# Latent attention on eight cores: narrow first-pass tiles of two and four heads in one bank, and a new order of the ring items

## The chip, the cores and the metric

One Trainium2 chip, all 8 cores, each with a whole program of its own and no traffic between them. The time is that of the slowest core, in microseconds (us) on the device.

## What is computed

The program is a chain of attention and feed-forward layers. The change touches the second one, an attention with a compressed query and a compressed key, 16 heads over 512 positions, three branches that are added with gates:

```
nq  = _rms(x @ w_cq, g_qnorm);  ckv = _rms(x @ w_ckv, g_kvnorm)
q   = [nq @ w_dq_nope, rope(nq @ w_dq_rope)]            # 16 heads, 32 + 64 wide
k1  = [ckv @ w_dk_nope, rope(x @ w_krope) / 16]         # latent branch
ks  = [.., rope(..)] of (the 32 selected positions @ w_selk)
kw  = [.., rope(..)] of (x @ w_wink)                    # window branch
a1  = _attn(q, k1, v1, causal=True)
a2  = _attn(q, ks, vs, causal=False)
a3  = _attn(q, kw, vw, causal=True)
out = (g0 * a1 + g1 * a2 + g2 * a3) @ w_proj
```

`_attn` is a softmax over scores of q and k, scaled by 96 ** -0.5, times v.

## The kernel before

`mla_heads` (L1415) works through eight **quads** (`QUADS`): four groups `g` of four heads, for each the latent branch (quads 0, 2, 4, 6) and then the window branch (1, 3, 5, 7). Each causal softmax takes two passes over the scores.

The **first pass** finds the row maxima in bf16. For head `j` and query tile `i` (128 queries), TensorE multiplies the queries with the (i + 1) x 128 keys that they may see (L1549), adds a mask to the last 128 columns with a matmul of the identity (L1551), and VectorE reduces the bank to one negative maximum per query (L1805, into `NM`). There are 16 such tiles a quad, items `("max", n, j, i)`, head after head, each head from the widest tile (512 columns) to the narrowest (128).

The **second pass** computes the scores of keys against queries, in fp32, four heads side by side in banks 0 to 3, in three units (`scores(n, u, parts)`, L1593): parts 0 to 2 are the 96 dimensions in three pieces of 32, part 3 adds the maxima. They come from the item `("turn", n)` (L1556), which turns `NM` into a row, and from its copy on ScalarE into `AUG` (L1685). ScalarE takes the exponentials (L1719), GpSimd cuts the triangle above the diagonal (`cut`, L1882), and `values` (L1610) multiplies them with the values (bank 4) and with ones (bank 5) for the sums. `invert` (L1819, L1822) and `turn_back` (L1827, L1832) on VectorE make the reciprocals of the sums.

Banks 6 and 7 are a **ring** for all else, the **items**: the maxima; the projections of the next group, `q` and `win` with three parts each and `latent` (L1521 to L1525); `ks`, the selected keys (L1529); `pick_scores` (L1564), `turn_picked` (L1569) and `picked` (L1573), which are the selected branch; and three kinds that come once. Item m uses bank 6 + m % 2, and TensorE may fill it only when the reader of item m - 2 has signalled (`wait_taken` in `put`). VectorE reads the maxima, parts 0 and 1 of the projections (two products each, L1764 and L1765), `ks` and `pick_scores`; ScalarE reads the others. `ks` is given free by its third VectorE instruction (L1774), and three more (L1777, L1779, L1785) follow it.

The order is written out by hand: nine places a quad (`GAPS`, `gaps_of`) between the blocks of scores and values. During quad n, the maxima of quad n + 1 and the projections of the next group are put into them. Each engine walks through the same lists in the same order. The three parts of `q` or `win` go through a stage in bf16 (`cast`, L1711), and SyncE copies them into the layout of the first pass, three DMAs a head (L1487), which the maxima of that head wait for. At the end of the stage the four groups are multiplied with the output matrix (L1655, L1661).

In `put`, a maximum before the change:

```
pe.matmul(bank[:, 0:(i + 1) * P], first_q(g)[:, j, i * P:(i + 1) * P], first_k(n)[:, j, 0:(i + 1) * P], ...)
mm = pe.matmul(bank[:, i * P:(i + 1) * P], m.identb[:], m.mask_qk[:], start=False, stop=True, ...)
```

Of the kernel before, what the change touches and what calls it, by code (L numbers as in the profile page):

```python
# [26 lines left out]
ALU = mybir.AluOpType  # L27
# [1121 lines left out]
FIRST_TILES = [3, 2, 1, 0]  # L1149
GAPS = 9  # L1150
MAXES_IN_GAP = {LATENT: [0, 1, 2, 2, 3, 2, 1, 3, 2], WINDOW: [0, 1, 2, 2, 2, 2, 2, 2, 3]}


def maxima(n):

    return [("max", n, j, i) for j in range(4) for i in FIRST_TILES] if n < len(QUADS) else []


def gaps_of(n):

    g, x = QUADS[n]
    gaps = [[] for _ in range(GAPS)]
    gaps[0].append(("turn", n))
    if g + 1 < NG and x == LATENT:
        for gap, item in ((1, ("q", g + 1, 0)), (2, ("q", g + 1, 1)), (3, ("q", g + 1, 2)), (1, ("latent", g + 1))):
            gaps[gap].append(item)
    elif g + 1 < NG:
        for gap, item in ((1, ("win", g + 1, 0)), (2, ("win", g + 1, 1)), (3, ("win", g + 1, 2)), (7, ("ks", g + 1))):
            gaps[gap].append(item)
    if n == 0:  # L1170
        for gap, item in ((1, ("window_values", 2)), (5, ("vs",)), (6, ("window_values", 3))):
            gaps[gap].append(item)
    if x == LATENT:
        gaps[5].append(("pick_scores", g))
    else:
        gaps[6].append(("turn_picked", g))
        gaps[8].append(("picked", g))
    rest = maxima(n + 1)
    for gap, count in zip(gaps, MAXES_IN_GAP[x]):
        now, rest = rest[:count], rest[count:]  # L1180
        gap[:] = now + gap if ("pick_scores", g) in gap else now[:1] + gap + now[1:]
    return gaps
# [232 lines left out]
def mla_heads(nc, m, mw):  # L1415
# [3 lines left out]
    with ExitStack() as ctx:  # L1419
# [48 lines left out]
        def last_max(n):  # L1468
            return ("max", n, 3, FIRST_TILES[-1])
# [3 lines left out]
        with nc.Block() as block:  # L1473
# [34 lines left out]
            def _(pe):  # L1508
# [5 lines left out]
                def put(item):  # L1514
# [25 lines left out]
                    elif kind == "max":  # L1540
                        _, n, j, i = item
                        g, x = QUADS[n]
                        if i == FIRST_TILES[0]:
# [3 lines left out]
                            else:  # L1547
                                pe.wait_ge(moved("win", j), 16 * 3 * (g + 1))
                        pe.matmul(bank[:, 0:(i + 1) * P], first_q(g)[:, j, i * P:(i + 1) * P], first_k(n)[:, j, 0:(i + 1) * P],  # L1549
                                  start=True, stop=False, skip_group_check=True)  # L1550
# [116 lines left out]
            def _(act):  # L1667
# [67 lines left out]
                for n, (g, x) in enumerate(QUADS):  # L1735
# [7 lines left out]
                    if g + 1 < NG:  # L1743
                        cast(n + 2)
# [9 lines left out]
            def _(dve):  # L1754
# [90 lines left out]
                for n, (g, x) in enumerate(QUADS):  # L1845
# [5 lines left out]
                    if n:  # L1851
                        invert(n - 1)
                        turn_back(n - 1)
# [883 lines left out]
```

## Time and profile before

| | us |
|---|---|
| median of 3 runs (687.68 to 688.25) | 687.78 |
| the profiled execution | 693.67 |
| its span, core 5 | 691.7 |
| spans of the eight cores | 674.6 to 691.7 |
| TensorE busy, core 5 | 566.9 (82%) |
| VectorE busy | 373.5 (54%) |
| ScalarE busy | 285.6 (41%) |
| GpSimd busy | 103.6 (15%) |
| the stage of the change, first item to last matmul of L1661 | 194.6 to 432 |

All times of the trace are us from the start of the span of core 5. PE is TensorE's matmuls and PEld its weight loads, DVE is VectorE, ACT is ScalarE, POOL is GpSimd, SP is SyncE. The ends of matmuls are modelled, so that two matmuls that follow each other without a wait overlap in the rows. The granted clock is given as a share of 2.4 GHz. An fp32 matmul is two instructions in the trace.

### The profile page before, as it was taken

How to read it: one execution, taken by the hardware profiler on the slowest of the kernel's cores; microseconds unless marked ns; L12 is line 12 of the kernel's file. 1: busy time of each engine (PE TensorE's matmuls, PEld its weight loads, DVE VectorE, ACT ScalarE, POOL GpSimd, SP SyncE). 2: the span in 40 equal slices, each digit the busy share in tenths (PEclk: the TensorE clock that was granted, in tenths of full speed). 3: DMA queues.
4: the chain of work that ended last, by engine and by line, in shares of the span. 5: the costliest groups of instructions: out<-in, count | busy, mean ns of one | idle time of the engine just before them, and what ended most of it. 6: DMA issues, size and time to landing. Idle time of an engine off the chain costs nothing. (4 is left out here: it accounts for less than half of the span.)

```text
span 691.7 us, 11872 instructions; the slowest of 8 cores (674.6 to 691.7 us)
## 1 busy us (share of the span) xinstructions
PE 566.9 (82%) x4529; PEld 339.2 (49%) x4529; DVE 373.5 (54%) x971; ACT 285.6 (41%) x542; POOL 103.6 (15%) x113
## 2 busy tenths in 40 slices
PE   6878688897788998998999898558879775799973
PEld 3766354554442433444444355434545444566753
DVE  3667667353755445455446441767733367533346
ACT  2314777552631333423424322277756342254421
POOL 2024001100411222312223311400110000000000
PEclk9996999998797998999999999899999976688885
DMA  9300000002002002000000000000000001100000
GB/s 261 119 1 1 0 2 1 1 1 76 0 20 72 24 9 62 9 23 24 10 24 20 6 1 1 1 0 3 1 1 1 0 1 61 50 2 1 1 0 8
DMA packets 7513, 15.61 MB, mean 23 GB/s; under 512 B 1953, under 2 KB 6433, under 8 KB 7202
## 3 DMA queue, kind: packets, MB, share of 16 engines
q1 hardware_dynamic: 7458, 14.86, 7.1%
q8 instruction: 36, 0.59, 0.4%
q14 instruction: 19, 0.16, 0.1%
HBM read 11.05 MB, written 0.13 MB: 16 GB/s over the span
## 5 line engine op out<-in xcount | busy, mean ns | idle before, releaser
L1805 DVE TENSOR_REDUCE NM<-bank 128x1 bf16<-128x512 f32 (+3 forms) x128 | 60.4, 491 | 83.1 <-PE bank L1551 82.0
L911 DVE TENSOR_REDUCE Qp<-bank 128x1 bf16<-128x128 f32 (+3 forms) x128 | 55.2, 484 | 27.2 <-PE bank L488 26.6
L811 ACT ACTIVATE big<-bank 128x512 f32<-128x512 f32 (+1 forms) x96 | 47.5, 530 | 7.2 <-PE bank L497 6.4
L486 PE MATMUL bank<-Q,QB 128*128 128x128 bf16 (+3 forms) x128 | 34.8, 319 | 7.0 <-DVE Qp L911 5.3
L1719 ACT ACTIVATE probs<-bank 128x1024 f32<-128x1024 f32 x32 | 31.1, 1025 | 21.7 <-PE bank L1593 21.7
L495 PE MATMUL bank<-QB,Q 128*128 128x512 bf16 (+3 forms) x128 | 31.6, 299 | 7.3 <-ACT big L811 7.2
L452 PE MATMUL bank<-X,tables_sb 128*128 128x128 f32 x180 | 25.2, 302 | 4.7 <-PEq L628 1.8
L1551 PE MATMUL bank<-maskqkb,identb 128*128 128x128 bf16 x128 | 28.9, 229 | 0.0
L446 ACT ACT_TABLE_LOAD x17 | 21.8, 1283 | 16.6 <-PEq L161 9.7
L1882 POOL TENSOR_SCALAR_AFFINE_SELECT probs<-probs 128x512 f32<-128x512 f32 x24 | 16.1, 685 | 78.9 <-ACT probs L1719 78.9
L2348 PE MATMUL bank<-probs,PT 128*64 128x128 f32 (+1 forms) x128 | 27.1, 373 | 0.9 <-ACT Q L2397 0.6
L488 PE MATMUL bank<-maskqkb,identb 128*128 128x128 bf16 x128 | 27.7, 229 | 0.0
L1048 ACT ACTIVATE big<-bank 128x512 f32<-128x512 f32 x30 | 16.9, 596 | 26.0 <-PE bank L998 26.0
L452 PEld LDWEIGHTS bank<-X,tables_sb 128*128 128x128 f32 x180 | 23.9, 214 | 6.2 <-issue 5.7
L2351 PE MATMUL bank<-probs,big 128*64 128x128 f32 (+1 forms) x128 | 26.9, 374 | 0.0
L1593 PE MATMUL bank<-Q 32*128 32x512 f32 (+3 forms) x256 | 26.0, 523 | 0.6 <-ACT probs L1719 0.5
L426 POOL COPY A<-g16b 128x512 f32<-128x512 f32 x9 | 5.5, 610 | 139.4 <-DVE g16b L420 139.4
L1549 PE MATMUL bank<-K1B,QB 96*128 96x512 bf16 (+1 forms) x64 | 20.2, 331 | 7.0 <-DVE NM L1805 4.0
L497 PE MATMUL bank<-maskkqb,identb 128*128 128x128 bf16 x128 | 24.5, 219 | 0.0
L495 PEld LDWEIGHTS bank<-QB,Q 128*128 128x128 bf16 x128 | 12.4, 97 | 23.7 <-issue 14.3
L2348 PEld LDWEIGHTS bank<-probs,PT 128*64 128x64 f32 x128 | 18.1, 156 | 9.9 <-issue 5.6
L1593 PE MATMUL bank<-Q,Qp 32*128 32x512 f32 (+3 forms) x256 | 21.8, 452 | 0.8 <-ACT probs L1719 0.8
(436 smaller groups left out, 1315.7 us busy)
## 6 DMA issues: line engine op xcount, KB each, us to landing
weights_sb<-weights SPq DMA_DIRECT2D x1, 4942.0 KB, 22.2
big<-s_weights SPq DMA_DIRECT2D x1, 1856.0 KB, 8.6
QB<-Kp SPq DMA_DIRECT2D x48, 32.0 KB, 1.9
KWB<-Kp SPq DMA_DIRECT2D x48, 32.0 KB, 1.9
big<-m_weights SPq DMA_DIRECT2D x1, 1280.0 KB, 6.5
big<-m_weights SPq DMA_DIRECT2D x2, 640.0 KB, 4.1
tables_sb<-tables SPq DMA_DIRECT2D x1, 665.0 KB, 8.0
K1B<-Kp SPq DMA_DIRECT2D x16, 32.0 KB, 1.9
```

What stands on the lines that cost most here:

```text
L452: pe.matmul(bank[:, 0:P], m.ident, m.X[:, 0, :], start=True, stop=True)
L486: pe.matmul(bank[:, 0:(i + 1) * P], q[:, i * P:(i + 1) * P], k[:, 0:(i + 1) * P], start=True, stop=False, skip_group_check=True)
L488: pe.matmul(bank[:, i * P:(i + 1) * P], m.identb[:], m.mask_qk[:], start=False, stop=True, skip_group_check=True).then_inc(done, 1)
L495: pe.matmul(bank[:, at:at + WIDTH[kt]], k[:, kt * P:(kt + 1) * P], q[:, kt * P:SEQ], start=(n == 0), stop=False, skip_group_check=True)
L811: act.activation(probs[:, n % 6, UNIT_AT[u]:UNIT_AT[u] + unit_cols(u)], m.ps[2 + (3 * n + u) % 2][:, 0:unit_cols(u)], ACT.Exp, scale=scale ...
L911: dve.tensor_reduce(q_parts[:, 8 * (n // 2) + 2 * i + n % 2, MAX_COL:MAX_COL + 1], max_bank(m, 4 * n + i)[:, 0:(i + 1) * P], AX.X, ALU.max ...
L1551: mm = pe.matmul(bank[:, i * P:(i + 1) * P], m.identb[:], m.mask_qk[:], start=False, stop=True, skip_group_check=True)
L1593: mm = pe.matmul(m.ps[j][:, at:at + WIDTH[kt]], keys, queries, start=(part == 0 and at_piece == 0), stop=(part == 3), skip_group_check=True)
L1719: act.activation(m.probs[u][:, j:j + 2, 0:cols], X[:, j:j + 2, 0:cols], ACT.Exp, scale=scale).then_inc(s["probs"], 1)
L1805: done = dve.tensor_reduce(m.NM[:, i, 32 * j:32 * j + 1], bank[:, 0:(i + 1) * P], AX.X, ALU.max, negate=True)
L2348: pe.matmul(m.ps[4][r, cols], b.v[g % 2][:, kt, r], p, start=(kt == 0), stop=(kt == NT - 1), skip_group_check=True)
L2351: mm = pe.matmul(m.ps[5][r, cols], m.pick8[:, (8 - g) % 8:(8 - g) % 8 + 64], p, start=(kt == 0 and g == 0), stop=(kt == NT - 1 and g == PA ...
```

## The change

Three things are changed, in `mla_heads` and the tables ahead of it.

First, narrow tiles share. The tiles of 512 and of 384 columns stay single (four each); those of 256 columns come two heads to a bank, and those of 128 columns four heads to a bank. Each head still has its own matmul, but one mask matmul, with the mask repeated over the heads, and one reduction serve the whole bank. A quad has 11 such items instead of 16, in the order of `FIRST_PASS`: the widest tiles of all heads first.

Second, a quad has eight places instead of nine, most with two items, and the blocks between them are cut anew: parts 0 and 1 of the first unit stand ahead of place 0, part 2 behind it, and the third unit is one block.

Third, `picked`, `turn_picked`, `ks` and the projections take other places; with them, `cast` goes ahead of the exponentials of the second unit in window quads, and `invert` ahead of the items of place 3.

```diff
-FIRST_TILES = [3, 2, 1, 0]
-GAPS = 9
-MAXES_IN_GAP = {LATENT: [0, 1, 2, 2, 3, 2, 1, 3, 2], WINDOW: [0, 1, 2, 2, 2, 2, 2, 2, 3]}
+GAPS = 8
+FIRST_PASS = [(3, (j,)) for j in range(4)] + [(2, (j,)) for j in range(4)] + [(1, (0, 1)), (1, (2, 3)), (0, (0, 1, 2, 3))]
+MAX = ("max",)
...
+    if x == LATENT:
+        plan = [[("turn", n), ("q", g + 1, 0)], [MAX, ("q", g + 1, 1)], [MAX, ("latent", g + 1)], [MAX, ("q", g + 1, 2)],
+                [MAX, MAX], [MAX, ("pick_scores", g)], [MAX, MAX], [MAX, MAX, MAX]]
+    else:
+        plan = [[("turn", n), ("win", g + 1, 0)], [MAX, ("win", g + 1, 1)], [MAX, ("win", g + 1, 2)], [MAX, ("turn_picked", g)],
+                [MAX, MAX], [MAX, ("picked", g)], [MAX, MAX, MAX], [("ks", g + 1), MAX, MAX]]
     if n == 0:
...
+        for gap, item in ((3, ("window_values", 2)), (4, ("window_values", 3)), (6, ("vs",))):
+            plan[gap].append(item)
...
@@ put, in TensorE's program
+                        cols = (i + 1) * P
+                        tiles = bank[:, 0:cols * len(heads)].rearrange("p (j c) -> p j c", c=cols)
+                        for at, j in enumerate(heads):
+                            pe.matmul(tiles[:, at, :], first_q(g)[:, j, i * P:(i + 1) * P], first_k(n)[:, j, 0:cols],
+                                      start=(at == 0), stop=False, skip_group_check=True)
+                        mm = pe.matmul(tiles[:, :, i * P:cols], m.identb[:],
+                                       m.mask_qk[:].unsqueeze(1).to_broadcast([P, len(heads), P]), start=False, stop=True,
                                        skip_group_check=True)
...
@@ the quad in TensorE's program
-                    scores(n, 0, [0])
+                    scores(n, 0, [0, 1])
                     fill(0)
-                    scores(n, 0, [1, 2])
+                    scores(n, 0, [2])
                     fill(1)
...
                     values(n, 0, [0], [5], True)
                     fill(5)
-                    scores(n, 2, [0, 1])
+                    scores(n, 2, [0, 1, 2, 3])
                     fill(6)
-                    scores(n, 2, [2, 3])
                     values(n, 1, [1], [4, 5], False)
                     fill(7)
-                    fill(8)
@@ ScalarE
                     take_all(gaps[2] + gaps[3])
+                    if g + 1 < NG and x == WINDOW:
+                        cast(n + 2)
                     exponentials(n, 1)
-                    if g + 1 < NG:
+                    if g + 1 < NG and x == LATENT:
                         cast(n + 2)
-                    take_all(gaps[4] + gaps[5] + gaps[6])
+                    take_all(gaps[4] + gaps[5])
                     exponentials(n, 2)
-                    take_all(gaps[7] + gaps[8])
+                    take_all(gaps[6] + gaps[7])
@@ VectorE
+                        _, _, i, heads = item
+                        tiles = bank[:, 0:(i + 1) * P * len(heads)].rearrange("p (j c) -> p j c", j=len(heads))
+                        to = m.NM[:, i, :].rearrange("p (j r) -> p j r", r=32)[:, heads[0]:heads[-1] + 1, 0]
+                        done = dve.tensor_reduce(to, tiles, AX.X, ALU.max, negate=True)
...
-                    take_all(gaps[1])
+                    take_all(gaps[0] + gaps[1])
                     if x == WINDOW:
                         scale_picked(g)
-                    take_all(gaps[2] + gaps[3])
+                    take_all(gaps[2])
                     if n:
                         invert(n - 1)
+                    take_all(gaps[3])
+                    if n:
                         turn_back(n - 1)
```

Three places of TensorE's order, before and after. In the changed kernel the line numbers are a few lower: L1545 and L1547 are a maximum and its mask, L1590 is scores, L1607 values, L1521 `ks`, L1561 `pick_scores`, L1566 `turn_picked`, L1570 `picked`.

The end of quad 5, a window quad, before (from the values to the last maximum; L1529 is `ks`, L1573 `picked`):

```order
L1610 MATMUL bank<-probs,PT 32x384 x4
L1610 MATMUL bank<-probs,ones 32x384 x4
L1549 MATMUL bank<-K1B,QB 128x128
L1551 MATMUL bank<-maskqkb,identb 128x128
L1529 MATMUL bank<-probs,big 128x32 x3
L1549 MATMUL bank<-K1B,QB 128x512
L1551 MATMUL bank<-maskqkb,identb 128x128
L1549 MATMUL bank<-K1B,QB 128x384
L1551 MATMUL bank<-maskqkb,identb 128x128
L1573 MATMUL bank<-Y,big 128x512
L1549 MATMUL bank<-K1B,QB 128x256
L1551 MATMUL bank<-maskqkb,identb 128x128
```

and the same end now:

```order
L1545 MATMUL bank<-K1B,QB 128x384
L1547 MATMUL bank<-maskqkb,identb 128x128
L1545 MATMUL bank<-K1B,QB 128x256 x2
L1547 MATMUL bank<-maskqkb,identb 128x2x128
L1607 MATMUL bank<-probs,PT 32x384 x4
L1607 MATMUL bank<-probs,ones 32x384 x4
L1521 MATMUL bank<-probs,big 128x32 x3
L1545 MATMUL bank<-K1B,QB 128x256 x2
L1547 MATMUL bank<-maskqkb,identb 128x2x128
L1545 MATMUL bank<-K1B,QB 128x128 x4
L1547 MATMUL bank<-maskqkb,identb 128x512
L1590 MATMUL bank<-Q 128x512 x8
```

`picked` no longer stands there, `ks` is followed by two maxima, and two parts of the next quad's scores come before its `turn`.

The middle of quad 4, a latent quad, before (from the first values to the scores of the third unit; L1564 is `pick_scores`):

```order
L1610 MATMUL bank<-probs,ones 32x512 x4
L1549 MATMUL bank<-KWB,QB 128x512
L1551 MATMUL bank<-maskqkb,identb 128x128
L1549 MATMUL bank<-KWB,QB 128x384
L1551 MATMUL bank<-maskqkb,identb 128x128
L1564 MATMUL bank<-probs,Q 128x128 x12
L1593 MATMUL bank<-Q 128x256 x8
```

and now:

```order
L1607 MATMUL bank<-probs,ones 32x512 x4
L1545 MATMUL bank<-KWB,QB 128x384
L1547 MATMUL bank<-maskqkb,identb 128x128
L1561 MATMUL bank<-probs,Q 128x128 x12
L1590 MATMUL bank<-Q 128x256 x8
L1590 MATMUL bank<-Q,K 128x256 x4
L1590 MATMUL bank<-AUG,onesb 128x256 x4
```

One maximum instead of two stands between the values and `pick_scores`, and the scores of the third unit are no longer parted by one.

The end of quad 7, the last, before:

```order
L1593 MATMUL bank<-Q,Qp 128x256 x8
L1569 MATMUL bank<-tables_sb,big 128x128 x4
L1593 MATMUL bank<-Q,Qp 128x256 x4
L1593 MATMUL bank<-AUG,onesb 128x256 x4
L1610 MATMUL bank<-probs,PT 32x384 x4
L1610 MATMUL bank<-probs,ones 32x384 x4
L1573 MATMUL bank<-Y,big 128x512
L1610 MATMUL bank<-probs,PT 32x128 x4
```

and now:

```order
L1607 MATMUL bank<-probs,PT 32x512 x4
L1607 MATMUL bank<-probs,ones 32x512 x4
L1570 MATMUL bank<-Y,big 128x512
L1590 MATMUL bank<-Q,Qp 128x256 x12
L1590 MATMUL bank<-AUG,onesb 128x256 x4
L1607 MATMUL bank<-probs,PT 32x384 x4
L1607 MATMUL bank<-probs,ones 32x384 x4
L1607 MATMUL bank<-probs,PT 32x128 x4
```

`picked` comes before the scores of the third unit, `turn_picked` still earlier, and nothing but values stands behind these scores.

## Rows read from the trace of the kernel before

**Rows 1.** The cores: span and mean granted clock.
```profile
core 4: 690.3 us, clock 0.894
core 5: 691.7 us, clock 0.894
```

**Rows 2.** Busy time by window, core 5, one row a quad, quads 0 to 7.
```profile
core 5: us, PE busy (x) PEld busy (x) DVE busy (x) ACT busy (x) POOL busy (x), PEclk, DMA share, GB/s
218.30:248.60 30.30, 27.53 (x222) 12.81 (x218) 12.10 (x23) 10.41 (x15) 4.98 (x6) 0.97 0.14 41
248.60:276.80 28.20, 25.34 (x234) 11.12 (x230) 14.75 (x33) 9.21 (x13) 7.84 (x8) 0.90 0.14 39
276.80:304.00 27.20, 25.44 (x248) 12.62 (x244) 13.36 (x26) 9.54 (x14) 7.47 (x8) 0.98 0.08 21
304.00:330.70 26.70, 23.85 (x234) 10.60 (x231) 14.76 (x33) 9.21 (x13) 7.84 (x8) 0.97 0.06 16
330.70:358.30 27.60, 25.83 (x249) 12.82 (x246) 13.36 (x26) 9.53 (x14) 7.47 (x8) 0.96 0.08 20
358.30:384.30 26.00, 23.15 (x235) 10.58 (x232) 14.76 (x33) 9.21 (x13) 7.20 (x8) 1.00 0.06 17
384.30:407.40 23.10, 21.22 (x241) 11.04 (x238) 11.42 (x24) 6.55 (x9) 5.61 (x8) 1.00 0.01 1
407.40:426.50 19.10, 16.23 (x214) 7.67 (x210) 2.98 (x6) 7.20 (x10) 4.97 (x6) 0.96 0.01 2
sum 208.20, PE 188.59 PEld 89.26 DVE 97.50 ACT 70.87 POOL 53.37; mean PE 23.57 PEld 11.16 DVE 12.19 ACT 8.86 POOL 6.67
```

**Rows 3.** Waits of TensorE, 218.3 to 426: total us, times, longest.
```profile
PE bank L1549 <- DVE NM L1805: 5.1, 14, 0.5
...
PE bank L1610 <- POOL big L1882: 2.1, 1, 2.1
```

**Rows 4.** Timeline of TensorE, end of quad 5: start, length, instruction, idle before.
```profile
379.59 0.34 PE L1549 MATMUL bank<-K1B,QB 96*128 96x384 bf16 x1 [0.27 <-DVE KS L1774]
...
381.18 1.12 PE L1573 MATMUL bank<-Y,big 128*128 128x512 f32 x2 [1.20 <-DVE NM L1805]
...
382.99 0.23 PE L1549 MATMUL bank<-K1B,QB 96*128 96x128 bf16 x1 [0.51 <-ACT big L1696]
383.05 0.22 PE L1551 MATMUL bank<-maskqkb,identb 128*128 128x128 bf16 x1
383.20 1.14 PE L1593 MATMUL bank<-Q 32*128 32x512 f32 x8
```

**Rows 5.** Timeline of TensorE, quad 4: a mask matmul and the next item.
```profile
355.23 0.22 PE L1551 MATMUL bank<-maskqkb,identb 128*128 128x128 bf16 x1
355.29 0.38 PE L1549 MATMUL bank<-KWB,QB 96*128 96x512 bf16 x1
```

**Rows 6.** Groups of VectorE by shape, 218 to 426: the widest and narrowest reductions.
```profile
L1805 DVE TENSOR_REDUCE NM<-bank 128x1 bf16<-128x512 f32 x28 | 19.4, 693 | 38.4 <-PE bank L1551 38.4
...
L1805 DVE TENSOR_REDUCE NM<-bank 128x1 bf16<-128x128 f32 x28 | 8.2, 294 | 25.4 <-PE bank L1551 25.2
```

**Rows 7.** Opening: SyncE's copies, time to landing, TensorE's second, fourth and last item.
```profile
202.63 7.31 SPq L1487 DMA_DIRECT2D QB<-Kp  x12
...
QB<-Kp SPq DMA_DIRECT2D x48, 32.0 KB, 1.9
...
207.84 0.34 PE L1549 MATMUL bank<-K1B,QB 96*128 96x384 bf16 x1 [0.65 <-ACT Kp L1677]
...
208.89 0.23 PE L1549 MATMUL bank<-K1B,QB 96*128 96x128 bf16 x1 [0.49 <-DVE NM L1805]
...
216.06 0.31 PE L1551 MATMUL bank<-maskqkb,identb 128*128 128x128 bf16 x1
```

**Rows 8.** Timelines, quad 1: a projection on TensorE and its second product on VectorE.
```profile
251.19 1.08 PE L1523 MATMUL bank<-YT,big 128*128 128x512 f32 x2
...
252.91 0.68 DVE L1765 TENSOR_TENSOR big<-bank,tables_sb 128x512 f32<-128x512 f32 x1
```

**Rows 9.** Timeline of TensorE, from quad 1 to quad 2: a block of scores.
```profile
274.80 2.09 PE L1593 MATMUL bank<-Q 32*128 32x512 f32 x8
```

More of the change, by code:

```diff
@@ L1148 @@
 QUADS = [(g, x) for g in range(NG) for x in (LATENT, WINDOW)]
-FIRST_TILES = [3, 2, 1, 0]
-GAPS = 9
-MAXES_IN_GAP = {LATENT: [0, 1, 2, 2, 3, 2, 1, 3, 2], WINDOW: [0, 1, 2, 2, 2, 2, 2, 2, 3]}
+GAPS = 8
+FIRST_PASS = [(3, (j,)) for j in range(4)] + [(2, (j,)) for j in range(4)] + [(1, (0, 1)), (1, (2, 3)), (0, (0, 1, 2, 3))]
+MAX = ("max",)
 def maxima(n):
-    return [("max", n, j, i) for j in range(4) for i in FIRST_TILES] if n < len(QUADS) else []
+    return [("max", n, i, heads) for i, heads in FIRST_PASS] if n < len(QUADS) else []
@@ L1159, in gaps_of @@
 def gaps_of(n):
     g, x = QUADS[n]
[L1162 to L1169, printed above, removed]
-    if n == 0:
-        for gap, item in ((1, ("window_values", 2)), (5, ("vs",)), (6, ("window_values", 3))):
-            gaps[gap].append(item)
@@ L1173, in gaps_of @@
[L1173 to L1182, printed above, removed]
+    if x == LATENT:
[4 more added lines that the diff above has]
+                [MAX, MAX], [MAX, ("picked", g)], [MAX, MAX, MAX], [("ks", g + 1), MAX, MAX]]
@@ L1185 @@
+    if n == 0:
+        for gap, item in ((3, ("window_values", 2)), (4, ("window_values", 3)), (6, ("vs",))):
+            plan[gap].append(item)
+    rest = iter(maxima(n + 1))
+    gaps = [[next(rest, None) if item == MAX else item for item in gap] for gap in plan]
+    new = ("q", "win", "latent", "ks")
+    return [[item for item in gap if item and not (item[0] in new and item[1] == NG)] for gap in gaps]
 OPENING = [("q", 0, 0), ("q", 0, 1), ("q", 0, 2), ("latent", 0), ("pick",), ("ks", 0), ("window_values", 0),
@@ L1468, in last_max @@
         def last_max(n):
[L1469 removed]
+            return ("max", n, 0, (0, 1, 2, 3))
         picked = m.picked_probs.rearrange("p (n k) -> p n k", k=KEEP)
@@ L1540, in put @@
                     elif kind == "max":
-                        _, n, j, i = item
+                        _, n, i, heads = item
                         g, x = QUADS[n]
-                        if i == FIRST_TILES[0]:
+                        if i == NT - 1:
+                            j = heads[0]
                             pe.wait_ge(moved("q", j), 16 * 3 * (g + 1))
@@ L1548, in put @@
                                 pe.wait_ge(moved("win", j), 16 * 3 * (g + 1))
-                        pe.matmul(bank[:, 0:(i + 1) * P], first_q(g)[:, j, i * P:(i + 1) * P], first_k(n)[:, j, 0:(i + 1) * P],
-                                  start=True, stop=False, skip_group_check=True)
-                        mm = pe.matmul(bank[:, i * P:(i + 1) * P], m.identb[:], m.mask_qk[:], start=False, stop=True,
+                        cols = (i + 1) * P
[5 more added lines that the diff above has]
+                                       m.mask_qk[:].unsqueeze(1).to_broadcast([P, len(heads), P]), start=False, stop=True,
                                        skip_group_check=True)
```

6 lines of the change are left out of this document (1 added, 5 removed).

## The prediction

> **What bounds the kernel now.** I read the cores first: core 5 is the slowest at 691.7 us, core 4 is 1.4 us shorter [rows 1]. The change touches one stage alone, the 16 heads of the latent attention, from 206 to 433 us of core 5. The busy shares by quad come next [rows 2]: over the eight quads TensorE works 188.59 of 208.20 us, no other engine over half. It is the bound here, and a gain is only what fills its 19.6 us of idle, shortens its work or raises its clock. The waits of TensorE name who leaves it idle [rows 3]: most often the VectorE reductions (`NM`) that must empty one of the two ring banks before TensorE may fill it again.
>
> The timeline places the waits. A window quad stands still at the end, where the chain of the selected keys (L1770 to L1785) holds VectorE up [rows 4]: 0.27, 1.20 and 0.51 us; the three others of that quad are 0.21, 0.20 and 0.46. A latent quad has 0.20, 0.48, 0.56, 0.28, 0.12 and 0.11. The printed idle is short of the loss: a mask matmul is drawn 0.22 long, yet the next bf16 matmul starts 0.06 after its start when nothing holds it [rows 5]. The ends are modelled; after an fp32 matmul the overlap is smaller, so I add 0.13 a wait. A window quad then loses 2.85 + 6 x 0.13 = 3.6 us, a latent one 1.76 + 0.78 = 2.5 [rows 2]. Quad 0 (2.77 idle, nine waits) loses 3.9, quad 6 (1.88, seven) 2.8, quad 7 (2.87, three) 3.3. Together 26.
>
> **The change part by part.**
>
> *Narrow tiles share a bank.* Of 16 items a quad, 11 are left. The multiplied columns are the same: the four matmuls of 256 columns and four of 128 stay, and five mask matmuls less are replaced by broader ones over the same 16 x 128 columns. TensorE saves nothing here. VectorE reads the same columns with five instructions less; by 693 ns for 512 columns against 294 for 128 [rows 6], one instruction costs 160 ns beside 1.04 a column, of which some 80 ns overlap with its neighbour, so 0.4 us a quad. VectorE is busy 14.8 of 26 us: hidden. What counts is that a bank is now asked for five times less, and that no reduction is shorter than 0.55 us, so that one covers the filling of the other bank.
>
> *Every place has at most two items, mostly, and a place is followed by at least 0.9 us of other matmuls.* An item waits for the reader of the item two before it. With a wide item the round trip (fill, reduction, release) is 1.05 us [rows 7]. So an item that is first or second in its place finds its bank free wherever a block of scores, values or projections lies between. I went through the new order with the durations of the old trace, and three kinds of waits stay:
> - the second projection of a quad needs the bank of the first, whose two VectorE products end 2.40 us after the projection begins [rows 8]; TensorE gets there after 2.28 (projection 1.0, scores 1.0, item 0.28). With the release: 0.2 us.
> - where three maxima stand together (last place of a latent quad, last but one of a window quad) the third waits 1.05 less 0.46 for two fills: 0.6 us.
> - the last maximum of a window quad needs the bank of `ks`, released by L1774: as now, 0.27 + 0.13 = 0.4 us [rows 4].
> The 1.20 and 0.51 us go, for `picked` now stands before the scores of the third unit and `ks` has nothing behind it but two maxima and two parts of the next scores (2 us), which cover the chain. The 0.20 us for L1819 go too, since `invert` now runs one place earlier. Window quads lose 1.2 instead of 3.6 (three of them: -7.2), latent ones 0.8 instead of 2.5 (two: -3.5). Quad 0: its exponentials have one projection less over them (a 0.5 us longer wait) and the places with a third item cost 1.3; 3.2 instead of 3.9 (-0.7). Quad 6: 1.1 instead of 2.8 (-1.7).
>
> *Last quad.* `picked` stood behind the scores, so that its copy (L1696) and the addition on GpSimd (L1900) held up the last cut, and TensorE waited 2.1 us for it [rows 3]. Now it comes 2 us of scores earlier; the cut ends about 2.2 us after the scores (exponentials 1.1, start-up 0.3, cut 0.63), covered by 2.0 us of values. 1.1 instead of 3.3: -2.2. Sum of the waits: **-15.3**.
>
> *Fewer changes between bf16 and fp32.* Scores start 0.15 after a mask matmul, another bf16 matmul 0.06 after it [rows 4, 5]. The order has such steps into scores, values or `pick_scores` 41 times before and 26 times now: 15 x 0.09 = **-1.3 us**.
>
> *Opening.* The copies to `QB` are issued for 7.31 us from 202.63 [rows 7], three per head, and the new order asks for head 3 at its fourth item instead of its thirteenth. With some 1.9 us to land, head 3 is there at 211.3; seven items follow at about 0.55 us each, and the last fill starts near 215.3 instead of 216.06. Between -1.0 and, were each head 0.5 us later, +0.5; I take **-0.5**.
>
> *ScalarE.* `cast` moves ahead of the exponentials of the second unit in window quads. It needs 1.05 us; the 1.3 us of scores that TensorE still has to do cover most of it, and the exponentials are wanted only 3.9 us after these scores. I take nothing, and 1 us in each of three quads if the cover went. SyncE's copies start at the same place or earlier in a quad and have ten microseconds: nothing.
>
> *Clock.* In quads 1 to 4 core 5 has granted clocks of 0.90 to 0.98 [rows 2]; a block of scores takes 2.09 us at 274.80, right behind the waits at the end of quad 1, and 1.14 at 383.20, at the end of quad 5 [rows 4, 9]: the 1.2 GHz level against 2.4. 28.2 x 0.10 + 27.2 x 0.02 + 26.7 x 0.03 + 27.6 x 0.04 = 5.3 us are lost so. If the drops go with the waits, core 5 gains 5; but core 4 has only one short drop of some 1.7 there, and starts 1.4 ahead, so the maximum over the cores gains about 3. Bounds 0 and -5: **-3**.
>
> Sum: -15.3 - 1.3 - 0.5 - 3.0 = -20. Many waits of the old order are small ones of 0.1 to 0.3 us, and such a walk through an order finds few of them. I allow 0.5 us for each of eight quads, **+4**: the forecast is -16 us. The profiled execution took 693.67 us (span 691.7), 0.9% over the 687.78 of the median; 16 us are 2.3%, so 687.8 becomes **672 us**.
>
> One thing no row shows: the mask matmul of two heads writes two runs of 128 columns that lie 256 apart; every mask matmul of the trace writes one run, at 0.06 us. I take 0.11 for its 256 columns. The Trainium skill (PSUM — Partial Sum Buffer, Specifications) says that a non-contiguous access pattern slows matmuls significantly; if that doubled them, 16 x 0.11 = 1.8 us would come back, and the forecast would be -14.
>
> **The rivals.**
> 1. *The waits move instead of going.* Each pair of a place asks for both banks, and two of them are now held by readers on ScalarE (`latent`, the third projection, `picked`) and by 1.3 us of `pick_scores`. If half of the 15.3 comes back and the clock stays as it is, -15.3/2 - 1.3 + 0.5 = -8 us: 680. For it: ScalarE's queue is in order, and a reader stands behind 1.9 us of exponentials. Against: ScalarE is busy 9 of 26 us and each such bank has over 2 us of other matmuls before it is asked for.
> 2. *Slower, by the clock.* If the short waits that stay (0.6 us behind a run of bf16 items) bring the clock down once per quad, as the waits at the end of quad 1 did, each such drop costs 28.2 x 0.10 + 27.2 x 0.02 = 3.4 us [rows 2]. The other terms give 13 us without the clock, so it decides from four drops more than now; with one in each of eight quads, six more, +20 - 13 = +7: 695. Against: quads 5 and 6 have a granted clock of 1.00 with waits up to 1.20 [rows 2, 4]. The Trainium skill (TensorE: Matmul & The Clock Gate, A second HAM failure mode: psum-queue depth-cycling) tells of a kernel that cycled through PSUM banks and idled briefly so often that its clock oscillated; by that rule the ring is just such a place, but the trace agrees only in part.
> 3. *No gain at the end.* Were another core or engine the bound, the time would stay at 688. TensorE's 90% in the stage speaks against.
>
> **How the numbers follow.** Forecast -23 to -11 us: 0.68. Rival 1, -11 to -2: 0.23. Rival 3, within 0.2% (1.4 us, about what a measurement can tell): 0.04. Rival 2 and anything slower: 0.05. The range is 665 (all of the -20, and a clock gain of 5 to 6) to 682 (into rival 1); about 0.15 to 0.2 is left out. Faster 0.91, same 0.04, slower 0.05.
>
> **What would show it.** Right: TensorE's idle over the eight quads near 10 us instead of 19.6; window quads of 23 to 24 us instead of 26 to 26.7, latent ones 25 to 26; no wait of L1570 (`picked`) on `NM`, the wait on GpSimd at the end under 0.5; TensorE's busy time in a quad unchanged at one clock. Wrong: waits of the maxima on ScalarE's readers, granted clocks under 0.9 in the quads, or an opening that ends after 216.3.

## The result, and the profile after

The changed kernel takes 661.40 us (median of 660.64, 661.40 and 663.88) against 687.78: a ratio of 0.962 with a 95% interval of 0.958 to 0.966, or 26 us less. One execution of each kernel in a slower state (728.20 and 706.28 us) is left out here, and so are the slow ones of the runs below. The forecast was 672 with a range of 665 to 682: the sign was right and the gain was 10 us too small, outside the range.

The cores come first in the profile after (span and mean granted clock of the slowest and the shortest):

```profile
core 1: 654.2 us, clock 0.924
core 2: 659.7 us, clock 0.918
```

All eight lie between these two. In the profile before, the two slowest cores [rows 1] were not like the rest: cores 4 and 5 had a lower granted clock in a later stage (265 us from the first output-projection matmul to the end, where the six others had 252 to 253), in that one execution. So the two kernels are compared by the middle of their cores, stage by stage. "Maxima" is from the first L1549 (now L1545) to the first block of scores, "quads" from there to the first matmul of the output projection, "rest" what follows; idle is the span of the quads less TensorE's busy time:

| median of the cores, us | maxima | quads | idle in them | granted clock | rest |
|---|---|---|---|---|---|
| before | 9.1 | 212.7 | 19.5 | 0.95 | 253.1 |
| after | 10.4 | 186.0 | 6.3 | 0.99 to 1.00 | 251.5 |
| difference | +1.3 | -26.7 | -13.2 | | -1.6 |

The change does not touch the rest: of the eight cores after it, five have 251.2 to 251.5 there and three 254.0 to 254.5, so its -1.6 is no gain to count.

The same two stretches as rows, the whole of the quads on core 1 of either kernel, before and then after (columns as in rows 2):

```profile
220.80:433.80 213.00, 193.57 (x1852) 90.61 (x1851) 97.88 (x205) 70.85 (x101) 53.37 (x58) 0.95 0.08 21
```

```profile
215.30:400.10 184.80, 178.51 (x1816) 86.85 (x1815) 93.17 (x169) 70.81 (x101) 53.60 (x58) 1.00 0.09 24
```

Two things moved: the idle time (213.00 - 193.57 = 19.4, now 6.3) and TensorE's busy time, 15.1 us less, most of which is the clock: 213.00 x 0.05 = 10.7 us were lost to it before, under 1 us now on this core and 2 us on the cores at 0.99. ScalarE and GpSimd did the same work in the same busy time, and VectorE lost 36 instructions and 4.7 us of it.

By quad, core 2 after, which answers to rows 2. The windows are cut at `turn`, which now stands behind two parts of the scores, not one, so the last one holds 2 us of scores less than its counterpart and the first stretch of scores, ahead of the table, 2 us more:

```profile
core 2: us, PE busy (x) PEld busy (x) DVE busy (x) ACT busy (x) POOL busy (x), PEclk, DMA share, GB/s
226.30:254.50 28.20, 26.08 (x217) 12.32 (x213) 11.43 (x18) 10.44 (x15) 4.94 (x6) 0.99 0.09 23
254.50:277.70 23.20, 22.55 (x230) 10.44 (x227) 13.97 (x28) 9.11 (x13) 7.90 (x8) 1.00 0.15 43
277.70:302.00 24.30, 23.84 (x242) 12.06 (x239) 12.69 (x21) 9.62 (x14) 7.45 (x8) 1.00 0.11 27
302.00:325.10 23.10, 22.45 (x229) 10.38 (x225) 13.97 (x28) 9.11 (x13) 7.89 (x8) 1.00 0.07 18
...
349.50:372.60 23.10, 22.45 (x229) 10.38 (x225) 13.97 (x28) 9.11 (x13) 7.89 (x8) 1.00 0.08 18
372.60:393.50 20.90, 20.21 (x236) 10.96 (x233) 11.19 (x20) 6.54 (x9) 4.99 (x6) 1.00 0.01 2
393.50:408.50 15.00, 14.38 (x206) 7.38 (x202) 2.57 (x5) 7.20 (x10) 5.02 (x6) 1.00 0.01 2
```

Window quads take 23.1 to 23.2 us, latent ones 24.3 to 24.4, at full clock. The waits of TensorE over those quads, core 2 (total us, times, longest):

```profile
PE bank L1545 <- DVE NM L1804: 3.1, 7, 0.5
PE bank L1590 <- ACT probs L1714: 0.8, 2, 0.6
PE bank L1517 <- DVE big L1762: 0.7, 1, 0.7
PE bank L1545 <- DVE KS L1771: 0.7, 3, 0.2
```

No wait is over 0.7 us. `picked` (now L1570) waits for nobody, and GpSimd has gone from the list. The end of quad 5, the place of rows 4, on the timeline of TensorE:

```profile
366.88 0.39 PE L1545 MATMUL bank<-K1B,QB 96*128 96x256 bf16 x2 [0.43 <-DVE NM L1804]
367.11 0.28 PE L1547 MATMUL bank<-maskqkb,identb 128*128 128x256 bf16 x1
...
368.74 0.86 PE L1521 MATMUL bank<-probs,big 128*128 128x32 f32 x6
369.43 0.39 PE L1545 MATMUL bank<-K1B,QB 96*128 96x256 bf16 x2
...
370.15 0.40 PE L1545 MATMUL bank<-K1B,QB 96*128 96x128 bf16 x4 [0.22 <-DVE KS L1771]
```

Where there were stands of 0.27, 1.20 and 0.51, one of 0.22 is left. The 0.43 is the third of three maxima that stand together, seven times in the whole.

### The profile page after: what moved, and what is told of

Its sections match the earlier page's. It is cut to its first block and busy times, and to the rows that moved or that the text cites. A ratio compares the mean times of both kernels' runs of the same rounds, so it can differ in the third digit from the quotient of the medians.

```text
span 659.7 us, 11752 instructions; the slowest of 8 cores (654.2 to 659.7 us)
## 1 busy us (share of the span) xinstructions
PE 542.8 (82%) x4489; PEld 330.2 (50%) x4489; DVE 369.0 (56%) x931; ACT 285.4 (43%) x542; POOL 103.8 (16%) x113
## 5 line engine op out<-in xcount | busy, mean ns | idle before, releaser
L1804 DVE TENSOR_REDUCE NM<-bank 128x1 bf16<-128x512 f32 (+3 forms) x88 | 54.6, 643 | 52.1 <-PE bank L1547 51.0
L452 PE MATMUL bank<-X,tables_sb 128*128 128x128 f32 x180 | 26.8, 314 | 4.7 <-PEq L628 1.8
L452 PEld LDWEIGHTS bank<-X,tables_sb 128*128 128x128 f32 x180 | 25.5, 226 | 6.3 <-issue 5.9
L488 PE MATMUL bank<-maskqkb,identb 128*128 128x128 bf16 x128 | 27.8, 229 | 0.0
L1048 ACT ACTIVATE big<-bank 128x512 f32<-128x512 f32 x30 | 16.7, 596 | 24.4 <-PE bank L998 24.4
L1680 ACT CAST AUG<-bank 128x512 bf16<-128x512 f32 x8 | 4.7, 585 | 48.8 <-PE bank L1553 48.8
L2347 PE MATMUL bank<-probs,PT 128*64 128x128 f32 (+1 forms) x128 | 22.6, 329 | 1.2 <-DVE probs L2449 0.6
L1590 PE MATMUL bank<-Q 32*128 32x512 f32 (+3 forms) x256 | 22.4, 478 | 0.2 <-ACT probs L1714 0.2
L1547 PE MATMUL bank<-maskqkb,identb 128*128 128x128 bf16 (+2 forms) x88 | 22.6, 257 | 0.0
L2350 PE MATMUL bank<-probs,big 128*64 128x128 f32 (+1 forms) x128 | 22.4, 329 | 0.0
L486 PEld LDWEIGHTS bank<-Q,QB 128*128 128x128 bf16 x128 | 12.9, 101 | 18.6 <-DVE Qp L911 12.3
L1590 PE MATMUL bank<-Q,Qp 32*128 32x512 f32 (+3 forms) x256 | 21.6, 451 | 0.6 <-ACT probs L1714 0.6
## 6 DMA issues: line engine op xcount, KB each, us to landing
weights_sb<-weights SPq DMA_DIRECT2D x1, 4942.0 KB, 22.2
```

The source lines that it names most:

```text
L452: pe.matmul(bank[:, 0:P], m.ident, m.X[:, 0, :], start=True, stop=True)
L486: pe.matmul(bank[:, 0:(i + 1) * P], q[:, i * P:(i + 1) * P], k[:, 0:(i + 1) * P], start=True, stop=False, skip_group_check=True)
L1547: mm = pe.matmul(tiles[:, :, i * P:cols], m.identb[:], m.mask_qk[:].unsqueeze(1).to_broadcast([P, len(heads), P]), start=False, stop=True, ...
L1590: mm = pe.matmul(m.ps[j][:, at:at + WIDTH[kt]], keys, queries, start=(part == 0 and at_piece == 0), stop=(part == 3), skip_group_check=True)
L1804: done = dve.tensor_reduce(to, tiles, AX.X, ALU.max, negate=True)
L2347: pe.matmul(m.ps[4][r, cols], b.v[g % 2][:, kt, r], p, start=(kt == 0), stop=(kt == NT - 1), skip_group_check=True)
```

## The experiments

Each was run beside the kernel before on one chip; the ratio is to that. The runs were made in three sessions, in which the kernel before took 686.6 us (`picked` put back, the stand filled, order alone, banks alone), 686.5 us (the changed kernel again, the opening, the third maximum, both) and 693.7 us (`picked` early, filled elsewhere, `cast`), so that only the ratios compare across them. Quads, idle and clock are over the cores, as above.

| run | us | ratio to before (95%) | quads | idle | clock |
|---|---|---|---|---|---|
| before | 687.78 | 1 | 212.7 | 19.5 | 0.95 |
| the changed kernel again | 661.66 | 0.964 (0.960 to 0.968) | 184.9 | 6.3 | 0.99 to 1.00 |
| `picked` put back | 671.63 | 0.975 (0.970 to 0.981) | 189.7 | 10.5 | 0.98 to 1.00 |
| before, the stand filled | 679.43 | 0.989 (0.986 to 0.992) | 206.5 | 17.2 | 0.98 to 0.99 |
| before, filled elsewhere | 697.20 | 1.005 (1.002 to 1.007) | 215.0 | 19.7 | 0.95 to 0.96 |
| before, `picked` early | 685.94 | 0.990 (0.987 to 0.994) | 207.1 | 16.3 | 0.96 to 0.98 |
| new order alone | 680.27 | 0.991 (0.988 to 0.995) | 202.5 | 11.4 | 0.95 to 0.98 |
| shared banks alone | 672.49 | 0.979 (0.975 to 0.982) | 195.5 | 11.5 | 0.98 to 0.99 |
| opening head by head | 657.49 | 0.958 (0.955 to 0.961) | 186.0 | 6.3 | 0.99 |
| third maximum moved | 657.93 | 0.959 (0.956 to 0.962) | 180.5 | 3.1 | 0.99 to 1.00 |
| both of these | 653.03 | 0.952 (0.949 to 0.955) | 181.6 | 3.1 | 0.99 |
| `cast` put back | 665.74 | 0.961 (0.957 to 0.965) | 185.7 | 6.3 | 0.99 to 1.00 |

My theory after the result: the waits went as forecast, and the clock gave three times what I had counted, because its drops go with the stands at the end of the window quads. The rivals: the waits gave more than forecast; or the clock depends on something else than these stands.

### The changed kernel, unchanged

> The changed kernel once more, as the base for the three kernels run beside it on this chip: 0.958 to 0.966 of the kernel before, quads 184.7 to 186.3 us, no clock drop in the quads before the last one.

0.964, with quads of 184.9 us (184.6 to 186.2), the same idle time and no drop of the clock in the quads but the end of the opening's: the result holds.

### `picked` back at the end of window quads

```diff
-                [MAX, MAX], [MAX, ("picked", g)], [MAX, MAX, MAX], [("ks", g + 1), MAX, MAX]]
+                [MAX, MAX], [MAX], [MAX, MAX], [("ks", g + 1), MAX, MAX, ("picked", g), MAX]]
```

> The changed kernel with picked back at the end of window quads, behind ks and two maxima. My theory is that the 1.2 GHz stretches of the quads come from the long wait at picked: then that wait (about 1.2 us) and the one behind it (0.5) return in quads 1, 3 and 5, 3 x 1.9 = 5.5 us, the wait on GpSimd in the last quad 2.1, and the granted clock of the quads falls from 1.00 to about 0.97 (two drops, 3.4 to 6.8 us): 11 to 14 us above the changed kernel. The rival, that the clock follows from the load of the whole stage, gives 7.5 us with the clock still at 1.00.

`picked` stands behind `ks` and two maxima again, ahead of the last one; with it the place of three maxima holds two. The waits of TensorE in the quads, core 2:

```profile
PE bank L1570 <- DVE NM L1804: 3.3, 3, 1.1
PE bank L1607 <- POOL big L1881: 2.1, 1, 2.1
```

Idle rose by 4.2 us and the quads by 3.7 (4.8 against the changed kernel's second profile). The stand of three times 1.1 us is back (it was 3.8 in all, 1.37 the longest, before), and so is GpSimd's 2.1. The clock mostly holds: five of eight cores keep theirs through the quads, and three fall once, right beside one of these stands. So the place is worth some 4 us of waits, and a stand of 1.1 us there is seldom followed by a drop. That part of my theory fell. The whole program is 1.1 to 1.3% over the changed kernel, 8 to 9 us; what is over the 4 to 5 us of the quads stands behind them (255.2 us against 251.5 and 253.2), and its cause is not shown.

### The kernel before, with matmuls in the stand

Ahead of `picked`, TensorE multiplies something into bank 0, which the next scores overwrite; what is computed stays the same.

```diff
+                    if kind == "picked" and item[1] + 1 < NG:
+                        pe.wait_ge(s["probs"], exps_count(2 * item[1] + 1, 2))
+                        for _ in range(4):
+                            pe.matmul(m.ps[0], m.identb[:], m.AUG[1][:], start=True, stop=True)
```

> The kernel before with four bf16 matmuls of 512 columns, whose result is overwritten, into bank 0 ahead of picked in quads 1, 3 and 5, where TensorE otherwise waits 1.2 us. No wait of another engine changes. If the long wait brings the clock down, the granted clock of the quads goes from 0.95 to 0.99 or 1.00 on most cores and the time falls by 3.4 to 6.8 us (0.5 to 1.0%). If the clock follows from the whole stage, the time stays or rises by up to 0.5 us.

The quads of core 3, then the same in the run that has these four matmuls ahead of the first scores of quads 1, 3 and 5 instead (core 1):

```profile
218.10:424.60 206.50, 189.37 (x1864) 89.60 (x1863) 97.80 (x205) 70.84 (x101) 53.37 (x58) 0.98 0.08 22
```

```profile
217.90:432.80 214.90, 195.31 (x1863) 91.17 (x1862) 97.88 (x205) 70.84 (x101) 53.36 (x58) 0.95 0.08 21
```

```diff
+                    if n in (1, 3, 5):
+                        pe.wait_ge(s["probs"], exps_count(n - 1, 2))
+                        for _ in range(4):
+                            pe.matmul(m.ps[0], m.identb[:], m.AUG[0][:], start=True, stop=True)
                     scores(n, 0, [0])
```

> The control to e2: the kernel before with the same four bf16 matmuls of 512 columns three times, but ahead of the first scores of quads 1, 3 and 5, where TensorE does not wait. If e2 gained by filling the wait, this one loses 3 x 0.9 = 2.7 us and the granted clock of the quads stays at 0.95 on most cores. If any added work of TensorE keeps the clock up, it gains as e2 did, less 2.7.

With more work for TensorE in the stand, the kernel is 1.1% faster; with the same work elsewhere, 0.5% slower at the old clock. Filling idle time with work saves none of itself, and the quads are 6.2 us shorter: 213 x 0.95 = 202 and 206.5 x 0.98 = 202, the same cycles at another clock. With the stands filled no core has a 1.2 GHz stretch in the quads but the end of the opening's, and two cores one in the last 2 us; with the same matmuls elsewhere all eight have two or three. In the kernel before, the drops inside the quads hang on the stands at the ends of quads 1, 3 and 5. This is shown.

### The kernel before, with `picked` early

```diff
-        gaps[6].append(("turn_picked", g))
-        gaps[8].append(("picked", g))
+        gaps[4].append(("turn_picked", g))
+        gaps[6].append(("picked", g))
```

> The kernel before with nothing changed but turn_picked (from place 6 to 4) and picked (from 8 to 6): picked stands between two parts of the third unit's scores, as it nearly does in the changed kernel. The two last maxima then follow ks directly and still wait for VectorE's chain. If it is the place of picked that brings the 1.2 GHz stretches, they go: 1.2 + 0.5 us of waits in three quads less a new wait of about 1.0 for a maximum, the 2.1 us on GpSimd at the end, and 6 to 7 us of clock: 9 to 12 us below the kernel before (0.983 to 0.987). If any wait of about 1 us behind ks does it, the clock stays at 0.95 and it is 3 to 5 us below.

Cores 4, 6 and 7 have spans of 2763 us and no idle time in this profile, so its stages are read on the five others. The timeline of TensorE on core 1, the ends of quads 1, 3 and 5:

```profile
276.20 0.39 PE L1549 MATMUL bank<-K1B,QB 96*128 96x256 bf16 x1 [1.37 <-DVE NM L1805]
...
331.23 0.28 PE L1549 MATMUL bank<-K1B,QB 96*128 96x256 bf16 x1 [1.20 <-DVE NM L1805]
...
383.46 0.28 PE L1549 MATMUL bank<-K1B,QB 96*128 96x256 bf16 x1 [1.20 <-DVE NM L1805]
```

These are the stands of L1573 in the kernel before (1.37, 1.20 and 1.20), to the hundredth. They never belonged to `picked`: the third ring item behind `ks` waits, whichever it is, until VectorE is through with `ks` and the first maximum behind it. Moving `picked` took away GpSimd's 2.1 us at the end and about 1 us more of idle (16.3 for 19.5), and the quads are 5.6 us shorter; the 1.0% lies between my two forecasts. What removed the stands in the changed kernel is that the third item behind `ks` is now `turn`, with two parts of the next scores ahead of it, for only two items are left behind `ks`: they carry six heads' tiles. Where a third stands directly behind them, the stand is there: 1.1 with `picked` put back and with the shared banks alone, 0.99 with the six tiles singly, in the order alone.

### The order alone, and the shared banks alone

The new places with sixteen tiles of one head each, in the same sequence of columns:

```diff
-FIRST_PASS = [(3, (j,)) for j in range(4)] + [(2, (j,)) for j in range(4)] + [(1, (0, 1)), (1, (2, 3)), (0, (0, 1, 2, 3))]
+FIRST_PASS = [(3, (j,)) for j in range(4)] + [(2, (j,)) for j in range(4)] + [(i, (j,)) for i in (1, 0) for j in range(4)]
+MERGED = [1] * 8 + [2, 2, 4]
...
+    gaps = [[one for item in gap for one in ([next(rest, None) for _ in range(next(counts))] if item == MAX else [item])]
```

> The changed kernel's order and places, but each narrow tile an item of its own again (16 a quad, all in the places of the shared ones, so that up to eight stand in a row). If sharing is what keeps VectorE's round trips off TensorE, each quad gains four to five uncovered round trips of some 0.4 us: 1.7 to 2.0 us a quad, 12 to 14 us above the changed kernel over seven quads, 674 to 676. If the new places do the work and sharing only saves instructions, it is at most 3 us above, 665.

And the eleven items in the nine places of the kernel before:

```diff
-GAPS = 8
+GAPS = 9
+MAXES_IN_GAP = {LATENT: [0, 1, 1, 1, 2, 2, 1, 2, 1], WINDOW: [0, 1, 1, 1, 2, 1, 1, 2, 2]}
...
+        gaps[6].append(("turn_picked", g))
+        gaps[8].append(("picked", g))
```

> The kernel before, nine places in the old order, with the 11 shared items instead of 16. If sharing does most of it, 10 us or more below the kernel before. My theory is that the waits at ks, picked and pick_scores stay because their readers and their places stay, with the 1.2 GHz stretches behind them, and that only some five short waits a quad go: 4 to 8 us below, 680 to 684.

The quads of the order alone (core 7) and the first row of its waits there, then the same of the shared banks alone (core 2), with two rows of waits:

```profile
221.70:426.90 205.20, 193.79 (x1852) 90.88 (x1851) 97.92 (x204) 70.81 (x101) 53.62 (x58) 0.95 0.08 21
```

```profile
PE bank L1547 <- DVE NM L1806: 6.4, 14, 1.0
```

```profile
220.60:416.00 195.40, 183.88 (x1817) 87.40 (x1816) 94.27 (x169) 70.84 (x101) 53.45 (x58) 0.98 0.08 23
```

```profile
PE bank L1578 <- DVE NM L1812: 3.3, 3, 1.1
PE bank L1615 <- POOL big L1888: 2.1, 1, 2.1
```

The third item behind `ks` of the order alone, end of quad 5, core 7:

```profile
385.30 0.23 PE L1547 MATMUL bank<-K1B,QB 96*128 96x128 bf16 x1 [0.99 <-DVE NM L1806]
```

Either alone takes 8 us off the idle time. In the quads the two add up: 10.2 us from the order, 17.2 from the banks, 26.7 with both. In the whole program the order alone gives 0.9%, the shared banks alone 2.1%, both 3.6 to 3.8%; what is over the sum is hardly clear of the intervals, and 2.5 us of it is the opening (9.1 us before, 11.6 with the order, 10.4 with the banks and with both). The order alone keeps many short waits (14 on narrow reductions, 1.0 the longest, where the four maxima of a wide item now stand one behind another), and its clock stays at 0.95 to 0.98 although no stand in its quads is over 1.0 us. The shared banks alone keep the 1.1 before `picked` and GpSimd's 2.1, and a clock of 0.98: seven of eight cores have one or two short drops beside these stands. I had expected 4 to 8 us of the banks; they gave some 14.

### Two places moved

The third of three maxima goes to a place where bank and reader are free; and in the opening the tiles come head by head, as their copies land:

```diff
-                [MAX, MAX], [MAX, ("pick_scores", g)], [MAX, MAX], [MAX, MAX, MAX]]
+                [MAX, MAX], [MAX, ("pick_scores", g), MAX], [MAX, MAX], [MAX, MAX]]
...
-                [MAX, MAX], [MAX, ("picked", g)], [MAX, MAX, MAX], [("ks", g + 1), MAX, MAX]]
+                [MAX, MAX], [MAX, ("picked", g), MAX], [MAX, MAX], [("ks", g + 1), MAX, MAX]]
```

> The changed kernel with one maximum moved from the place of three to behind pick_scores (latent quads) or picked (window quads), where 2.9 or 1.0 us of other matmuls cover the reader of the item two before. If a wait is only a matter of which item stands two before, the 0.43 to 0.46 us waits go in seven quads: idle 6.3 to about 3.2 us, quads 3.5 to 4.2 us shorter (185.5 to 181.6), 657 to 659 in all. If both banks are then held longer by pick_scores (VectorE 1.3 us) or by ScalarE, the waits come back at the next place and the gain is under 1.5 us.

```diff
+OPENING_PASS = [(3, (0,)), (2, (0,)), (3, (1,)), (2, (1,)), (1, (0, 1)), (3, (2,)), (2, (2,)), (3, (3,)), (2, (3,)), (1, (2, 3)),
+                (0, (0, 1, 2, 3))]
```

> The changed kernel, but in the opening the tiles of 512 and 384 columns go head by head and the shared tile of heads 0 and 1 comes before head 2. If the opening is slower than before because it asks for a head every item while the copies bring one every 1.83 us, the maxima of the opening take 8.8 to 9.5 us instead of 10.1 to 10.6, and the program is about 1.2 us shorter, the quads unchanged. If it is VectorE or the clock that sets the opening, it stays within 0.3 us.

The two together:

> Both of the last two together: 1.2 + 3.9 = 5 us below the changed kernel, 0.955 of the kernel before, if they are independent as the theory says.

The quads with the third maximum moved (core 5), and behind it all that is left of the waits there that is over 0.6 us in total:

```profile
215.70:396.20 180.50, 177.45 (x1817) 87.05 (x1816) 92.79 (x169) 70.81 (x101) 53.61 (x58) 0.99 0.09 25
```

```profile
PE bank L1590 <- ACT probs L1714: 0.8, 2, 0.6
PE bank L1517 <- DVE big L1762: 0.7, 1, 0.7
PE bank L1545 <- DVE KS L1771: 0.7, 3, 0.2
```

The 3.1 us of waits on `NM` in seven places are gone to the last one, and the quads are 4.4 us shorter than those of the changed kernel run beside it (184.9) at nearly the same clock: 3.2 of idle, and some 0.13 for each wait that has gone, which the rows do not print. The opening head by head takes 7.7 us instead of 10.4, where I had expected 8.8 to 9.5. Both together give 653.0 us, 0.952 of before and 1.2% under the changed kernel: the best version here.

### `cast` back behind the exponentials of the second unit

```diff
-                    if g + 1 < NG and x == WINDOW:
-                        cast(n + 2)
                     exponentials(n, 1)
-                    if g + 1 < NG and x == LATENT:
+                    if g + 1 < NG:
                         cast(n + 2)
```

> The changed kernel with cast behind the exponentials of the second unit again in window quads. I costed the move at nothing: within 0.3 us of the changed kernel (0.962 to 0.964 of the kernel before). If cast held the exponentials up, this one is 1 to 3 us faster; if the earlier copies matter, it is slower.

0.961 against 0.964 with intervals that overlap, quads of 185.7 between the 184.9 and 186.0 of the changed kernel, and the same idle time: no cost or gain of its move can be seen.

## Why the prediction fell short

**The waits (-15.3): right.** Counted as in the prediction, with 0.13 for each wait, TensorE lost 26 us in the quads before and loses 8.4 now: -17.6. By quad the loss is 0.9 in window quads (forecast 1.2), 0.6 in latent ones (0.8), 2.7 in quad 0 (3.2), 0.95 in quad 6 (1.1) and 0.9 in the last (1.1). Two of the three kinds of waits that I said would stay did: the third of three maxima (3.1 in seven places, 0.43 to 0.46 each, where I had said 0.6) and the last maxima behind `ks` (0.22 each). The third, 0.2 at the second projection of each quad, is there only once, in quad 0, with 0.67. `picked` was, however, the wrong name for the stand of 1.20: the run with `picked` early shows that it goes only with the second half of the sentence, "nothing behind `ks` but two maxima and two parts of the next scores". Of the signs that I had set, window quads (23.1 us) came in, and latent ones (24.3 for 25 to 26) and the idle time (6.3 for near 10) went further.

**The allowance (+4): wrong.** I added 0.5 us a quad for small waits that a walk through the order would miss. The walk had missed little: its 10.7 us are 2.3 over what is lost. Nothing in the trace had asked for the 4. With it the waits were forecast at -11.3, and they gave -17.6: this miss of 6.3 us is as large as that of the clock.

**The clock (-3): mis-sized, the largest miss of a single term.** It gave about 9: 213 x 0.05 = 10.7 us lost before, 186 x 0.01 = 1.9 or less after. I had read cores 4 and 5 alone, since they were the slowest, and counted what core 4 could gain. But these two were slowest for a lower clock in a later stage of that one execution, and in the quads they had 0.99 and 0.96, where five of the other six had 0.95 and quads of 213 us, not 206 and 210. In the executions that are timed it is probably such a core that ends last: core 1, with a span of 687.0, is the one that fits the median of 687.78. The difference of 5.9 us between the profiled execution and the median, which I noted and did not ask about, was a sign of it.

**Fewer changes between bf16 and fp32 (-1.3): in keeping.** A window quad without its loss took 26.0 - 3.6 = 22.4 and takes 23.1 - 0.9 = 22.2; 15 changes at 0.09 over eight quads are 0.17 a quad. No run takes it apart from the rest. I had also said that TensorE's busy time in a quad would be unchanged at one clock; in quad 5, at 1.00 both times, the rows have 23.15 and now 22.45. The 0.13 for each of four waits that went and these 0.17 make up 0.69 of it.

**Opening (-0.5): wrong sign, +1.3.** SyncE's copies and TensorE's items on core 2:

```profile
207.91 7.50 SPq L1479 DMA_DIRECT2D QB<-Kp  x12
...
214.89 0.38 PE L1545 MATMUL bank<-K1B,QB 96*128 96x512 bf16 x1 [1.38 <-DVE NM L1804]
215.11 0.22 PE L1547 MATMUL bank<-maskqkb,identb 128*128 128x128 bf16 x1
216.74 0.59 PE L1545 MATMUL bank<-K1B,QB 96*128 96x512 bf16 x1 [1.41 <-DVE NM L1804]
...
221.57 0.61 PE L1545 MATMUL bank<-K1B,QB 96*128 96x128 bf16 x4
```

Head 3 starts 8.83 us after the first copy is issued, where the forecast had 211.3 - 202.63 = 8.7. The two stands are put down to `NM`, but VectorE's reductions had ended 0.65 us or more before; the heads start 1.85 us apart, which is three copies of 0.62. So the arrival was right. The seven items after it took 5.2 us up to the last mask matmul instead of 3.9, which is past the 216.3 that I had set as a sign of being wrong (221.97 - 207.91 + 202.63 = 216.7). The fill of 512 columns takes 0.59 instead of 0.38, the 1.2 GHz level, from the second stand on; my 0.55 an item took no account of that level, although the last of [rows 7] has a mask matmul of 0.31 for the 0.22 of [rows 5], so that the old opening ended at the low level too. How much of the 1.3 is the level and how much VectorE's queue is not shown. The run with the opening head by head, in which less is left to do when head 3 comes, took 2.7 us off it.

**`cast` (0): in keeping** with its own run. **The last quad (-2.2): right.** The end of quad 7 on TensorE has no wait where GpSimd's 2.1 us stood:

```profile
407.09 0.40 PE L1607 MATMUL bank<-probs,ones 128*32 128x128 f32 x8
407.52 0.64 PE L1607 MATMUL bank<-big,PT 128*32 128x256 f32 x8
```

**The mask of two heads (0): right.** Groups by shape, core 2 (busy us, mean ns):

```profile
L1547 PE MATMUL bank<-maskqkb,identb 128*128 128x128 bf16 x64 | 14.6, 228 | 0.0
...
L1547 PE MATMUL bank<-maskqkb,identb 128*128 128x256 bf16 x16 | 4.7, 292 | 0.0
...
L1547 PE MATMUL bank<-maskqkb,identb 128*128 128x512 bf16 x8 | 3.3, 413 | 0.0
```

and on the timeline, end of quad 2:

```profile
298.48 0.28 PE L1547 MATMUL bank<-maskqkb,identb 128*128 128x256 bf16 x1
298.59 0.38 PE L1545 MATMUL bank<-KWB,QB 96*128 96x256 bf16 x2
```

The 256 columns in two runs lie on the line between 128 and 512 columns, each in one run: (413 - 228) / 384 = 0.48 ns a column, which gives 290. The ends are modelled, but the starts say the same: the next bf16 matmul comes 0.11 us after this mask matmul, as forecast, and 0.06 after one of 128 columns. There is no slowing down for these two runs. By the sentence of the Trainium skill that a non-contiguous pattern slows matmuls significantly (PSUM — Partial Sum Buffer, Specifications), they should stand out; here the measurement decides.

**The rivals.** No wait was moved to a reader on ScalarE beyond 0.6 us, so rival 1 did not come about, and the short waits that stayed brought no clock down, so neither did rival 2. Its rule, on idling briefly and often while a kernel cycles through banks (the Trainium skill, TensorE: Matmul & The Clock Gate, A second HAM failure mode: psum-queue depth-cycling), does not fit the kernel before: with its three stands filled and all the short waits left (17.2 us of idle) it has 0.98 to 0.99. It fits the order alone, where ten drops of the clock come with no wait over 0.8 us beside them. I had used the clock as a danger first, where it was a third of the gain. Rival 3 fell with the 26 us: TensorE was the bound.

Sum by measured terms: -17.6 - 1.3 + 1.3 - 9 = -26.6, against -26 measured. Put into the forecast, the clock of a typical core and no allowance would have given -15.3 - 1.3 - 0.5 - 9 = -26 as well.

**What stays open** is what makes the clock fall. For eight of the profiled runs, the table counts the stands at the ends of quads 1, 3 and 5 over all cores, and how many of them have a stretch at 1.2 GHz that begins within 2.4 us of the end of the stand.

| run | stands, us | with a drop |
|---|---|---|
| before | 1.37, 1.20, 1.20 | 14 of 24 |
| before, filled elsewhere | 1.36, 1.20, 1.20 | 18 of 24 |
| before, `picked` early (five cores) | 1.37, 1.20, 1.20 | 11 of 15 |
| before, the stand filled | none over 0.8 | none |
| shared banks alone | 1.09 | 11 of 24 |
| `picked` put back | 1.09 | 3 of 24 |
| new order alone | 0.99 | 16 of 24, and ten elsewhere |
| the changed kernel | none over 0.8 | none |

Nor is it always the same place. Quad 5 has the same stand of 1.20 as quad 3 and keeps its clock on core 5 [rows 2, 4], and on six other cores. On core 6 the drop comes there, and quads 1 and 3 keep theirs; `picked` takes 2.08 us for the 1.12 of [rows 4]:

```profile
375.07 2.08 PE L1573 MATMUL bank<-Y,big 128*128 128x512 f32 x2 [1.20 <-DVE NM L1805]
```

With `picked` early, quads 1 and 5 have drops on all five cores and quad 3 on one. So no single length of a stand decides, and I did not find the quantity that does.

## What to carry to other kernels

Before a clock term is sized, read every core, and ask whether the slowest core of the profiled execution is the one that ends last in the timed ones: a gap between that execution and the median is a question, not a remark. Where two engines hand two banks to and fro, fewer and wider items were worth more here than a better order (17.2 us of the quads against 10.2), and the two added up. A wait belongs to the queue of the reader, not to the item that stands there: find out what the reader is doing before moving the item.

## What the runs showed of the hardware

- Four more matmuls in each of three quads made the kernel 1.1% faster, by the clock alone (0.95 to 0.98); in another place they cost 0.5%.
- Equal stands did not bring equal drops: in one execution the 1.2 GHz level came behind quads 1 and 3 on most cores and behind quad 5 alone on core 6, with the same 1.37, 1.20 and 1.20 us on both.
- A matmul that writes two runs of 128 columns, 256 apart, took 292 ns, and the next matmul started 0.11 us behind it, no later than its 256 columns ask for.
- A reduction of a bank takes 693 to 694 ns for 512 columns, whether it gives one head's, two heads' or four heads' maxima; the number of results costs nothing. Core 2 of the changed kernel:

```profile
L1804 DVE TENSOR_REDUCE NM<-bank 128x1 bf16<-128x512 f32 x32 | 22.2, 693 | 32.5 <-PE bank L1547 32.5
L1804 DVE TENSOR_REDUCE NM<-bank 128x4 bf16<-128x512 f32 x8 | 5.6, 694 | 0.8 <-PE bank L1547 0.3
```
